# Opening a linear transformer inside a fused two-layer kernel: the first block projected ahead of the other three, routing's first products in between, and routing's chain of small operations spread over slots

## The chip, the cores and the metric

One Trainium2 chip, one of its cores. The metric is the device time of one execution in microseconds; before has three runs and one profiled execution. The engines are named PE (matmuls), DVE (vector), ACT (activations), POOL (GpSimd) and SP (issues most DMAs).

## What is computed

Two gated layers on x of shape (2, 1024, 128). The first multiplies a latent attention by a gate made of a fed-forward network in four-bit values. The second, which this change touches, runs two things on the same normalised tokens xn:

```
s = linear_transformer(xn)        # 6 layers, 16 heads of 8; tokens flipped in time first
for l in range(6):
    q, k, v = x @ Wq + bq, x @ Wk + bk, x @ Wv + bv
    a = causal_linear_attn(elu(q) + 1, elu(k) + 1, v)      # num / den, chunked cumulative sums
    y = layer_norm(x + a @ Wo + bo)
    x = layer_norm(y + gelu(y @ W1 + b1) @ W2 + b2)
g = silu(shared_swiglu(xn) + routed)                        # mixture of 32 experts, top 1
    logits = xn @ gate_w; expert = argmax; score = sigmoid(max)
    tokens times score are sorted by expert, each expert's SwiGLU runs on its tokens
out = x + s * g
```

## The kernel before, in words

The first layer ends at a barrier; after it `transformer_and_mixture` runs (L1014 on). Its 2048 tokens are four blocks of 512, and six layers of four blocks make 24 steps, numbered t = 4l + k. The order is written by hand, engine by engine, and kept by semaphores.

A **slot** (`slots`, L1792) works on several steps at once: i1 is being projected (q, k, features, values, transposed keys: `pe_project_q` L1204, `pe_project_k` L1209, `pe_values` L1217, `pe_keys` L1230), i2 attends (eight chunks of 64 tokens, L1253 to L1291), i3 leaves attention and goes up the feed-forward network, i4 comes down. `slot t` below is the one whose i2 is step t. A first call `slot(eng, (0, 0), None, None, None)` projects step 0 alone. Within a slot the loop over ch runs 0 to 8. In each chunk PE makes scores in two waves into the two banks `pa`; DVE multiplies them by the causal mask (`dve_chunk`, L1529, the "mask" of the texts); PE needs the masked result for the attention of that chunk and the free banks for the next one's scores. DVE's other work stands behind the mask of its chunk, in program order: `dve_values` (L1510), with the widened value bias (L1777) before it when a layer begins, is in chunk 5, and PE's keys (L1230, chunk 6) wait for it. ACT turns projections into features (L1408, L1410), copies the keys (L1427), makes 1/den (L1436, L1438) and the gelus (L1449).

**Routing** runs beside it: xn is turned (L1340), multiplied by the gate (L1348) into bank `pb[0]`, and DVE picks the best expert (`dve_route_top`, L1609 to L1614). `pe_route_counts` (L1356, L1357) counts tokens per tile and expert into `pb[0]` and `pb[1]`. In `dve_route` each operation is a **link**: it signals a semaphore, and DVE waits for it before the next. The links add up counts (L1623, L1626), round them to tiles (L1628 to L1634), and form each token's slot (L1636 to L1641). The table of experts comes from a comparison of 1,536 columns (L1643, in slot 2) and its sum (L1646, slot 3). Slot 1 uses `pb` for step 0's output, so PE waits there for `slots_done`.

**The opening** of before: PE flips blocks 0 and 1, turns xn, flips blocks 2 and 3, turns all four blocks, makes the gate product, and only then comes step 0's projection. SP loads the gate's and shared weights ahead of layer 0's.

## Time and profile before

| | us |
|---|---|
| three runs | 1277.8, 1282.17, 1282.35 (median 1282.17) |
| the profiled execution | 1279.28 |
| its span, first to last instruction | 1277.3 |
| PE busy | 1148.0 (90%) |
| DVE busy | 860.8 (67%) |
| ACT busy | 659.3 (52%) |
| POOL busy | 360.2 (28%) |
| mean granted clock of PE | 0.944 |

The granted clock is 1.0 when PE runs at 2.4 GHz and 0.5 at 1.2 GHz; a stretch's figure is the mean of the two. A busy share is an average over stages, and the time is decided by what the chain of waits passes through. In a row of the timeline the first two numbers are start and duration in microseconds, x is how many instructions were merged, and the bracket is how long the engine sat idle before and what released it. A row of fp32 matmuls counts two passes for one product.

### The profile page before, as it was taken

To read this page: it belongs to the slowest core of one execution; us is meant where nothing else is said; L and a number is where in the kernel's file an instruction comes from. 1 tells how busy PE (TensorE), PEld (TensorE's weight loads), DVE (VectorE), ACT (ScalarE), POOL (GpSimd) and SP (SyncE) were. 2 spreads that over 40 slices of the span, in tenths; PEclk is the share of its full clock that TensorE was granted. 3 is DMA by queue.
4 is the path that set the end of the run, shared out by engine and by line. 5 is a ranking of instruction groups with operands and counts; after the bars stand their busy time and mean duration, and the time that the engine had idled before them with its cause. 6 is when DMAs were issued, how large, how long until landed. Compare 5 with 4: busy or idle time off the path is not lost.

```text
span 1277.3 us, 36079 instructions
## 1 busy us (share of the span) xinstructions
PE 1148.0 (90%) x14934; PEld 692.6 (54%) x14934; DVE 860.8 (67%) x2196; ACT 659.3 (52%) x1190; POOL 360.2 (28%) x346
## 2 busy tenths in 40 slices
PE   5678898889898678998999999999999999999996
PEld 3333334434443344655665666566566656658894
DVE  4668878687777457776777667777766777754634
ACT  3136665565566445444564554555555545444542
POOL 2001101111112200343454333344333333431414
PEclk9669999998999877998999999999999999989999
DMA  3311034101000000000000000000000000034882
GB/s 112 121 40 40 17 115 138 40 1 40 3 1 3 19 20 2 5 11 8 24 12 11 17 15 9 4 20 9 2 6 17 9 4 19 3 117 145 246 279 74
DMA packets 53120, 56.71 MB, mean 44 GB/s; under 512 B 6017, under 2 KB 40029, under 8 KB 52957
## 3 DMA queue, kind: packets, MB, share of 16 engines
q1 hardware_dynamic: 51197, 52.08, 13.5%
q8 instruction: 118, 1.93, 0.6%
q0 software_dynamic: 1024, 2.10, 0.5%
q14 instruction: 45, 0.37, 0.1%
q10 hardware_dynamic: 736, 0.23, 0.1%
HBM read 42.56 MB, written 11.73 MB: 43 GB/s over the span
## 4 chain that ended last, share of the span: by engine, by line
PE 49%; DVE 7%; issue 3%; POOL 2%; ACT 2%; DMA 2%; SPq 0%; POOLq 0%; DVEq 0%; ACTq 0%
PE lt_pa L1253 10%; PE lt_pb L1323 7%; PE lt_pb L1332 7%; PE lt_pn L1273 5%; PE lt_pn L1269 3%; PE lt_pj L1868 2%; PE lt_pst L1291 2%; PE lt_pj L1237 2%; PE lt_pj L1230 2%; PE lt_pj L1217 2%; PE lt_pb L1313 2%; DVE lt_a_m L1529 1%; DMA moe_sorted_out<-lt_sum_space 1%; POOL lt_xs L2191 1%; PE lt_pb L1302 1%
## 5 line engine op out<-in xcount | busy, mean ns | idle before, releaser
L637 ACT ACTIVATE probs<-p 128x512 f32<-128x512 f32 (+3 forms) x384 | 178.8, 491 | 146.8 <-PE p L544 115.1
L662 DVE TENSOR_REDUCE rowmax<-p 128x2 f32<-128x256 f32 (+5 forms) x192 | 177.0, 953 | 66.8 <-PE p L528 66.0
L1529 DVE TENSOR_TENSOR lt_a_m<-lt_pa,g_tri_incl 128x512 f32<-128x512 f32 x192 | 132.6, 690 | 102.0 <-PE lt_pa L1253 101.3
L1253 PE MATMUL lt_pa<-lt_by_parity 32*64 32x128 f32 x3072 | 175.3, 298 | 14.4 <-DVE lt_a_m L1529 11.0
L1706 POOL TENSOR_TENSOR lt_rstd<-lt_rstd,g_minus_half 128x4 f32<-128x4 f32 x48 | 49.1, 1023 | 366.5 <-DVE lt_rstd L1569 366.5
L1253 PEld LDWEIGHTS lt_pa<-lt_by_parity 32*64 32x64 f32 x3072 | 80.4, 132 | 127.6 <-DVE lt_a_m L1529 56.2
L541 PE MATMUL p<-g_qpack,g_kpack 75*128 75x512 bf16 (+3 forms) x384 | 125.8, 341 | 16.3 <-ACT probs L637 8.0
L525 PE MATMUL p<-g_kpack,g_qpack 72*128 72x512 bf16 (+3 forms) x384 | 109.3, 359 | 16.4 <-DMA g_kpack<-parts_dram 8.1
L1323 PE MATMUL lt_pb<-lt_y_t,lt_w 128*128 128x512 f32 x192 | 102.5, 637 | 0.8 <-ACT g_attn L1449 0.8
L1408 ACT ACTIVATE lt_feature_space<-lt_pj,g_cols_neg 128x512 f32<-128x512 f32 x48 | 32.9, 686 | 128.1 <-PE lt_pj L1209 84.9
L541 PEld LDWEIGHTS p<-g_qpack,g_kpack 75*128 75x128 bf16 x384 | 37.5, 99 | 108.8 <-ACT probs L637 63.0
L1332 PEld LDWEIGHTS lt_pb<-lt_w,g_attn 128*128 128x128 f32 x768 | 89.4, 192 | 10.5 <-issue 10.5
L1332 PE MATMUL lt_pb<-lt_w,g_attn 128*128 128x128 f32 x768 | 89.6, 275 | 0.0
L1427 ACT ACTIVATE lt_by_parity<-lt_pj 64x512 f32<-64x512 f32 x96 | 56.6, 589 | 61.2 <-PE lt_pj L1230 60.1
L556 PE MATMUL po<-probs,v_now 128*32 128x512 f32 (+3 forms) x768 | 87.5, 524 | 0.3
L1273 PE MATMUL lt_pn<-lt_a_m,lt_by_parity 128*32 128x64 f32 x3072 | 84.3, 228 | 0.0
L1449 ACT ACTIVATE g_attn<-lt_pb,g_cols 128x512 f32<-128x512 f32 x96 | 63.8, 686 | 29.8 <-PE lt_pb L1323 29.5
L1552 DVE TENSOR_TENSOR lt_res<-lt_pb,lt_y_b 128x512 f32<-128x512 f32 x24 | 16.6, 691 | 85.9 <-PE lt_pb L1332 85.9
L1273 PEld LDWEIGHTS lt_pn<-lt_a_m,lt_by_parity 128*32 128x32 f32 x3072 | 52.7, 111 | 19.1 <-issue 3.3
L1443 ACT ACTIVATE lt_y_t<-lt_pb,g_cols 128x512 f32<-128x512 f32 x24 | 18.7, 777 | 82.3 <-PE lt_pb L1313 82.3
L525 PEld LDWEIGHTS p<-g_kpack,g_qpack 72*128 72x128 bf16 x384 | 35.5, 104 | 47.3 <-DVE rowmax L662 21.6
L528 PE MATMUL p<-g_mask_tok,g_ident 128*128 128x128 bf16 x256 | 59.2, 240 | 0.0
(317 smaller groups left out, 2267.9 us busy)
## 6 DMA issues: line engine op xcount, KB each, us to landing
lt_by_parity<-in_L_ffn_routed_w_dram SPq DMA_DIRECT2D x48, 384.0 KB, 4.0
g_qpack<-parts_dram SPq DMA_DIRECT2D x72, 64.0 KB
g_kpack<-parts_dram SPq DMA_DIRECT2D x72, 64.0 KB
moe_sorted_x<-g_zeros SPq DMA_DIRECT2D x6, 512.0 KB, 6.7
lt_w<-in_L_attn_W_dram SPq DMA_DIRECT2D x12, 256.0 KB, 2.6
lt_sum_space<-moe_sorted_x SPq DMA_DIRECT2D x24, 128.0 KB, 4.0
moe_sorted_out<-lt_sum_space SPq DMA_DIRECT2D x24, 128.0 KB, 4.1
parts_dram<-probs SPq DMA_DIRECT2D x6, 256.0 KB, 3.3
```

The lines of the kernel that those rows point to most:

```text
L525: last = pe.matmul(buf[:, bank, 0:w], q_at(i, h, qt * P, P, KROWS), k_at(i, h, lo, w, KROWS), start=True, stop=not diag)
L528: last = pe.matmul(buf[:, bank, w - P:w], g.ident16, g.mask_tok16, start=False, stop=True)
L541: last = pe.matmul(p2[n % 2][:, P * j:512], k_at(i, r, kt * P, P), q_at(i, r, 512 * q + P * j, 512 - P * j), start=True, stop=kt < 4 * q)
L556: last = pe.matmul(po[32 * r:32 * r + 32, P * j:512], v_now[i % 2][:, r, kt, :], probs[:, 4 * (s % 2) + r, P * j:512], start=kt == 0, stop ...
L637: act.activation(probs[:, 4 * (s % 2) + r, P * j:512], p2[n % 2][:, P * j:512], ACT.Exp).then_inc(exp_done, 1)
L662: dve.tensor_reduce(rowmax[:, h:h + n, qt], src, X, ALU.max).then_inc(sc1_reduced, 1)
L1253: last = pe.matmul(pa[64 * par:64 * par + 64, bank, P * slot:P * slot + P], k_t[k % 2][rows_, CH * ch:CH * ch + CH], qz[k % 2][rows_, par: ...
L1273: last = pe.matmul(out[32 * r:32 * r + 32, :], v_st[k % 2][:, ch, r, w, :], a_m[:, ch % 2, r % 2, r // 2, w, :], start=first and w == 0, s ...
L1323: pe.matmul(pb[c % 2][:, :], w1[:, P * c:P * c + P], y1_t[:, :], start=True, stop=True).then_inc(s.h_ready, 1)
L1332: last = pe.matmul(pb[0][:, P * j:P * j + P], h_t[:, c, P * j:P * j + P], w2[:, c, :], start=c == 0, stop=c == 3)
L1449: act.activation(h_t[:, c, :], pb[c % 2][:, :], ACT.Gelu, bias=g.cols[:, B1 + 4 * l + c:B1 + 4 * l + c + 1]).then_inc(s.gelu_done, 1)
L1529: dve.tensor_tensor(a_m[:, ch % 2, :, :, :, :].rearrange("p b s w i -> p b (s w) i"), pa[:, :, 0:VAR * CH].rearrange("p r (v i) -> p r v i ...
```

## The change

PE's opening is written out anew: two flips, block 0's turn, two flips, then at once step 0's q and k projection. Routing's turns, the turns of blocks 1 to 3 and the gate product stand in between its values and keys. The first, partial slot is gone; each engine has step 0's work written out. ACT starts with an exp of one column, and copies routing's turned tokens, which DVE did. SP loads layer 0's six weights first. `pe_route_counts` moves to the end of slot 0; ACT copies both banks of counts to SBUF (`n_earlier`, `n_tile`), PE waits for these copies and not for the finished slots, and DVE reads counts from SBUF. DVE's choice of the best expert goes to slot 0, chunks 2 to 6, the count chain to slot 1 (two links a chunk), the tile sums and ranks to slots 2 and 3, the comparison and its sum to slots 4 and 5. ACT's scores and copies go to slots 2 to 5 (four a slot), POOL's scatters to slots 6 to 13 (they were in 2 to 9).

```diff
+        flips = [pj[0], pj[1], pn, pst]
+        xn_banks = [pa[:, 0, :], pa[:, 1, :], pn, pst]
+
+        def pe_first_flip(pe, k):
+            for j in range(4):
+                n = TB * SEQ(k) + TB - 1 - (4 * HALF(k) + j)
+                last = pe.matmul(flips[k][:, P * j:P * j + P], g.rev, g.xn[:, n, :], start=True, stop=True)
+            last.then_inc(s.flip_ready, 1)
+
+        def pe_first_turn(pe, k):
+            pe.wait_ge(s.flip_kept, k + 1)
+            if k >= 2:
+                pe.wait_ge(s.xt_ready, k - 1)
+            for j in range(4):
+                last = pe.transpose(pb[k % 2][:, P * j:P * j + P], x_tok[:, k, j, :], g.ident)
+            last.then_inc(s.flip_turned, 1)
+
+        def pe_route_turn(pe, b):
+            if b >= 2:
+                pe.wait_ge(s.flip_kept, b + 1)
+            for j in range(4):
+                last = pe.transpose(xn_banks[b][:, P * j:P * j + P], g.xn[:, 4 * b + j, :], g.ident)
+            last.then_inc(r.xn_turned, 1)
...
             pe.wait_ge(r.small_in, 64)
-            pe.wait_ge(s.xt_ready, 4)
+            pe.wait_ge(s.xt_ready, 3)
...
             if i3 == (0, 0):
-                pe.wait_ge(r.slots_done, 1)
+                pe.wait_ge(r.counts_kept, 2)
...
+                if ch == 8 and i2 == (0, 0):
+                    pe_route_counts(pe)
...
+        def act_first_flip(act, k):
+            act.wait_ge(s.flip_ready, k + 1)
+            act.activation(x_tok[:, k, :, :].rearrange("p n c -> p (n c)"), flips[k][:, :], ACT.Copy).then_inc(s.flip_kept, 1)
+
+        def act_first_turned(act, k):
+            act.wait_ge(s.flip_turned, k + 1)
+            act.activation(x_t[:, k, :], pb[k % 2][:, :], ACT.Copy).then_inc(s.xt_ready, 1)
+
+        def act_xn_turned(act, b):
+            act.wait_ge(r.xn_turned, b + 1)
+            act.activation(xn_t[:, 512 * b:512 * b + 512], xn_banks[b][:, :], ACT.Copy).then_inc(r.xn_kept, 1)
+
         def act_route(act, t):
 
             if t == 0:
+                act.wait_ge(r.counts_ready, 1)
+                act.activation(n_earlier[:, :, :].rearrange("p a b -> p (a b)"), pb[0][:, :], ACT.Copy).then_inc(r.counts_kept, 1)
+                act.activation(n_tile[:, :, :].rearrange("p a b -> p (a b)"), pb[1][:, :], ACT.Copy).then_inc(r.counts_kept, 1)
+            if t == 2:
                 act.wait_ge(r.top_done, 1)
                 act.activation(score[:, :], top[:, :], ACT.Sigmoid).then_inc(r.score_done, 1)
                 act.wait_ge(r.score_done, 1)
-                for n in range(NT):
-                    last = act.activation(xs[:, n, :], g.xn[:, n, :], ACT.Copy, scale=score[:, n:n + 1])
-                last.then_inc(r.scaled, 1)
+            if 2 <= t < 6:
+                for n in range(4 * t - 8, 4 * t - 4):
+                    act.activation(xs[:, n, :], g.xn[:, n, :], ACT.Copy, scale=score[:, n:n + 1]).then_inc(r.scaled, 1)
...
+            if ch == 2:
+                dve.wait_ge(r.logits_ready, 1)
+                dve.wait_ge(r.iota_done, 4)
+                dve.tensor_reduce(top[:, :], logit, X, ALU.max).then_inc(r.top_done, 1)
+            if ch == 3:
+                dve.wait_ge(r.top_done, 1)
+                link(dve, dve.tensor_tensor(one_hot[:, :, :], logit, top[:, :].unsqueeze(2).to_broadcast(wide), ALU.is_equal))
+            if ch == 4:
+                link(dve, dve.tensor_tensor(one_hot[:, :, :], one_hot[:, :, :], place[:, :].unsqueeze(1).to_broadcast(wide), ALU.mult))
+            if ch == 5:
+                link(dve, dve.tensor_reduce(slot_f[:, :], one_hot[:, :, :], X, ALU.max))
+            if ch == 6:
+                dve.tensor_tensor(one_hot[:, :, :], one_hot[:, :, :], slot_f[:, :].unsqueeze(2).to_broadcast(wide),
+                                  ALU.is_equal).then_inc(r.one_hot_done, 1)
...
+            if t == 0:
+                dve_route_top(dve, ch)
+            if t == 1 and ch == 0:
+                dve.wait_ge(r.counts_kept, 2)
+                link(dve, dve.tensor_scalar(ahead[:, 0, :], n_tile[:, 0, :], 0.0, None, ALU.mult))
+            if t == 1 and ch < NCH:
+                for n in range(2 * ch, 2 * ch + 2):
+                    link(dve, dve.tensor_tensor(ahead[:, n + 1, :], ahead[:, n, :], n_tile[:, n, :], ALU.add))
...
+            if t == 2 and ch == 1:
...
+            if t == 2 and ch == 2:
...
+            if t == 2 and ch == 3:
                 link(dve, dve.tensor_copy(tiles_f[:, :], tiles_i[:, :]))
+            if t == 2 and ch == 4:
...
+            if t == 2 and ch == 6:
+                link(dve, dve.tensor_tensor(rank[:, :, :], n_earlier[:, :, :], ahead[:, 0:NT, :], ALU.add))
...
+            if t == 3 and ch == 1:
                 link(dve, dve.tensor_tensor(rank[:, :, :], rank[:, :, :], base[:, :].unsqueeze(1).to_broadcast(wide), ALU.add))
...
+            if t == 3 and ch == 3:
                 link(dve, dve.tensor_tensor(rank[:, :, :], rank[:, :, :], one_hot[:, :, :], ALU.mult))
...
+            if t == 3 and ch == 5:
                 link(dve, dve.tensor_reduce(slot_f[:, :], rank[:, :, :], X, ALU.add))
...
+            if t == 4 and ch == 5:
                 link(dve, dve.tensor_tensor(is_past[:, :, :], tiles_end[:, :].unsqueeze(1).to_broadcast(tall),
...
+            if t == 5 and ch == 5:
                 link(dve, dve.tensor_reduce(expert_f[:, :], is_past[:, :, :], X, ALU.add))
...
-            if t == 2:
+            if t == 6:
                 pool.wait_ge(r.slots_done, 1)
-                pool.wait_ge(r.scaled, 1)
+                pool.wait_ge(r.scaled, NT)
                 pool.wait_ge(g.slots_cleared, 16 * (NK // 8))
-            if 2 <= t < 10:
-                for n in range(2 * t - 4, 2 * t - 2):
+            if 6 <= t < 14:
...
-            slot(eng, (0, 0), None, None, None)
-            if eng_is_pe:
-                pe_route_counts(eng)
...
+                sp_layer(sp, 0)
...
-                for l in range(LAYERS):
+                for l in range(1, LAYERS):
...
+                pe_first_flip(pe, 0)
+                pe_first_flip(pe, 1)
+                pe_first_turn(pe, 0)
+                pe_first_flip(pe, 2)
+                pe_first_flip(pe, 3)
+                pe.wait_ge(s.flip_kept, 2)
+                pe_project_q(pe, 0, 0)
+                pe_project_k(pe, 0, 0)
+                pe_route_turn(pe, 0)
+                pe_route_turn(pe, 1)
+                pe_first_turn(pe, 1)
+                pe_route_turn(pe, 2)
+                pe_route_turn(pe, 3)
+                pe_values(pe, 0, 0)
+                pe_first_turn(pe, 2)
                 pe_route_gate(pe)
-                slots(pe_slot, pe, True)
+                pe_keys(pe, 0, 0)
+                pe_first_turn(pe, 3)
+                slots(pe_slot, pe)
...
+                act.activation(r_den[:, 0:1], g.ones[:, 0:1], ACT.Exp)
+                act_first_flip(act, 0)
+                act_first_flip(act, 1)
+                act_first_turned(act, 0)
+                act_first_flip(act, 2)
+                act_first_flip(act, 3)
+                act_feature(act, 0, 0, 0)
+                act_feature(act, 0, 0, 1)
+                act_xn_turned(act, 0)
+                act_xn_turned(act, 1)
+                mask_q(act, lambda o, i, m: act.activation(o, i, ACT.Copy, scale=m), 0, 0, ACT_VARS[0], s.qz_act)
+                act_first_turned(act, 1)
+                act_xn_turned(act, 2)
+                act_xn_turned(act, 3)
+                act_first_turned(act, 2)
+                act_keys(act, 0, 0)
+                act_first_turned(act, 3)
...
-                dve_route_top(dve)
+                mask = lambda o, i, m: dve.tensor_scalar(o, i, m, None, ALU.mult)
+                dve_elu(dve, 0, 0, 0)
+                dve_feature(dve, 0, 0, 0)
+                dve_elu(dve, 0, 0, 1)
+                dve_feature(dve, 0, 0, 1)
+                for v in DVE_VARS:
+                    mask_q(dve, mask, 0, 0, v, s.qz_dve)
+                dve_values(dve, 0, 0)
+                dve_sum_keys(dve, 0, 0)
+                dve_den(dve, 0, 0)
...
+                pool_slot(pool, (0, 0), None, None, None)
...
```

The first order shows PE from the start of `transformer_and_mixture` on, before. `lt_pj` holds flips and projections, `lt_pb` turns and gate logits.

```order
L2086 MATMUL lt_pj<-g_xn,g_rev 128x128 x8
L1340 MATMUL lt_pa<-g_ident,g_xn 128x128 x8
L1340 MATMUL lt_pn<-g_ident,g_xn 128x128 x4
L1340 MATMUL lt_pst<-g_ident,g_xn 128x128 x4
L2086 MATMUL lt_pj<-g_xn,g_rev 128x128 x8
L2095 MATMUL lt_pb<-g_ident,lt_x_tok 128x128 x16
L1348 MATMUL lt_pb<-lt_gate_w,lt_xn_t 128x32 x16
L1204 MATMUL lt_pj<-g_xn_t,lt_wq 128x512
L1209 MATMUL lt_pj<-g_xn_t,lt_wk 128x512
L1217 MATMUL lt_pj<-lt_wv,g_xn_t 64x64 x16
L1230 MATMUL lt_pj<-g_ident,lt_by_parity 64x128 x8
```

And now:

```order
L1345 MATMUL lt_pj<-g_xn,g_rev 128x128 x8
L1353 MATMUL lt_pb<-g_ident,lt_x_tok 128x128 x4
L1345 MATMUL lt_pn<-g_xn,g_rev 128x128 x4
L1345 MATMUL lt_pst<-g_xn,g_rev 128x128 x4
L1207 MATMUL lt_pj<-g_xn_t,lt_wq 128x512
L1212 MATMUL lt_pj<-g_xn_t,lt_wk 128x512
L1360 MATMUL lt_pa<-g_ident,g_xn 128x128 x8
L1353 MATMUL lt_pb<-g_ident,lt_x_tok 128x128 x4
L1360 MATMUL lt_pn<-g_ident,g_xn 128x128 x4
L1360 MATMUL lt_pst<-g_ident,g_xn 128x128 x4
L1220 MATMUL lt_pj<-lt_wv,g_xn_t 64x64 x16
L1353 MATMUL lt_pb<-g_ident,lt_x_tok 128x128 x4
```

The projections (L1204 and L1209, now L1207 and L1212) moved ahead of routing's turns, of three of the four block turns and of the gate product.

DVE in slot 0, before: mask, the first five operations of the count chain, the next chunk's mask, state, four links more, and elu.

```order
L1529 TENSOR_TENSOR lt_a_m<-lt_pa,g_tri_incl 128x512
L1623 TENSOR_SCALAR lt_ahead<-lt_pb 128x32
L1626 TENSOR_TENSOR lt_ahead<-lt_ahead,lt_pb 128x32 x4
L1529 TENSOR_TENSOR lt_a_m<-lt_pa,g_tri_incl 128x512
L1537 TENSOR_TENSOR lt_state<-lt_pst,g_quad_mask 128x32
L1626 TENSOR_TENSOR lt_ahead<-lt_ahead,lt_pb 128x32 x4
L1486 TENSOR_SCALAR lt_feature_space<-lt_feature_space 128x512
```

DVE in slot 0 now, chunks 1 to 3: in chunks 2 and 3 one wide operation of the choice of expert stands where four links stood, and in chunk 1 nothing.

```order
L1575 TENSOR_TENSOR lt_state<-lt_pst,g_quad_mask 128x32
L1524 TENSOR_SCALAR lt_feature_space<-lt_feature_space 128x512
L1567 TENSOR_TENSOR lt_a_m<-lt_pa,g_tri_incl 128x512
L1575 TENSOR_TENSOR lt_state<-lt_pst,g_quad_mask 128x32
L1644 TENSOR_REDUCE lt_top<-lt_pb 128x16
L1567 TENSOR_TENSOR lt_a_m<-lt_pa,g_tri_incl 128x512
L1575 TENSOR_TENSOR lt_state<-lt_pst,g_quad_mask 128x32
L1647 TENSOR_TENSOR lt_one_hot<-lt_pb,lt_top 128x512
```

The count chain moved one slot on, the 1,536-column comparison two. This is DVE in chunk 5 of slot 4 now: the comparison between the state (L1575) and the values (L1548).

```order
L1575 TENSOR_TENSOR lt_state<-lt_pst,g_quad_mask 128x32
L1688 TENSOR_TENSOR lt_is_past<-lt_tiles_end,lt_number 128x1536
L1548 TENSOR_TENSOR lt_by_parity<-lt_pj,lt_bv_now 64x32x2x8 x2
L1696 TENSOR_SCALAR lt_by_parity<-lt_by_parity,g_var_mask 128x512
L1567 TENSOR_TENSOR lt_a_m<-lt_pa,g_tri_incl 128x512
```

It stood in the same chunk of slot 2; nothing else changed around it.

## Rows read from the trace of the kernel before

**Rows 1.** Windows, one per stage: from:to, its us, then busy time per engine

```profile
core 0: us, PE busy (x) PEld busy (x) DVE busy (x) ACT busy (x) POOL busy (x), PEclk, DMA share, GB/s
441.90:472.15 30.25, 23.73 (x145) 17.94 (x145) 13.58 (x21) 12.63 (x19) 5.80 (x7) 0.73 0.14 40
472.15:498.35 26.20, 20.57 (x424) 12.07 (x423) 20.59 (x54) 10.75 (x18) 2.80 (x2) 0.83 0.01 3
498.35:524.70 26.35, 25.26 (x448) 13.91 (x442) 16.99 (x43) 17.23 (x31) 6.91 (x5) 0.90 0.01 2
524.70:556.00 31.30, 29.02 (x495) 17.97 (x494) 22.30 (x56) 15.18 (x20) 14.09 (x10) 0.95 0.04 13
556.00:589.75 33.75, 29.81 (x495) 18.48 (x495) 22.81 (x60) 15.18 (x20) 12.10 (x10) 0.90 0.02 6
589.75:617.20 27.45, 27.07 (x479) 17.16 (x478) 19.39 (x55) 15.07 (x20) 12.44 (x10) 1.00 0.03 10
786.15:816.30 30.15, 27.52 (x495) 17.45 (x494) 22.29 (x57) 15.07 (x20) 10.06 (x8) 1.00 0.01 2
```

**Rows 2.** The chain of waits through the opening: start us, us, what

```profile
441.94 3.75 PE lt_pj L2086 x16
...
452.42 3.87 PE lt_pb L1348 x32
456.29 1.88 PE lt_pj L1204 x2
...
458.90 1.28 ACT L1410
460.19 0.63 ACT lt_feature_space L1410
...
468.80 1.71 PE lt_pb L1356 x2
...
473.38 1.06 PE lt_pj L1237 x2
```

**Rows 3.** Timeline of the opening: start us, us, engine, line, operation

```profile
443.74 0.47 SPq L1784 DMA_DIRECT2D lt_wq<-in_L_attn_Wq_dram  x1
444.03 0.60 ACT L2110 ACTIVATE lt_x_tok<-lt_pj 128x512 f32<-128x512 f32 x1 [8.51 <-PE lt_pj L2086]
...
447.30 1.95 PE L2086 MATMUL lt_pj<-g_xn,g_rev 128*128 128x128 f32 x16
...
449.09 1.04 PE L2095 MATMUL lt_pb<-g_ident,lt_x_tok 128*128 128x128 f32 x8
...
463.75 1.50 DVE L1777 TENSOR_SCALAR lt_bv_now<-g_rows 64x512 f32<-64x512 f32 x2
465.36 1.41 DVE L1510 TENSOR_TENSOR lt_by_parity<-lt_pj,lt_bv_now 64x512 f32<-64x512 f32 x2
...
466.92 1.89 PE L1230 MATMUL lt_pj<-g_ident,lt_by_parity 128*64 128x128 f32 x8 [1.71 <-DVE lt_by_parity L1510]
...
467.99 2.41 ACT L1427 ACTIVATE lt_by_parity<-lt_pj 64x512 f32<-64x512 f32 x4 [4.05 <-PE lt_pj L1230]
```

**Rows 4.** Timeline, PE's keys in slots 2, 3 and 11

```profile
547.45 1.36 PE L1230 MATMUL lt_pj<-g_ident,lt_by_parity 128*64 128x128 f32 x8 [2.13 <-DVE lt_by_parity L1510]
...
580.43 1.89 PE L1230 MATMUL lt_pj<-g_ident,lt_by_parity 128*64 128x128 f32 x8 [3.80 <-DVE lt_by_parity L1510]
...
808.98 1.03 PE L1230 MATMUL lt_pj<-g_ident,lt_by_parity 128*64 128x128 f32 x8 [2.25 <-DVE lt_by_parity L1510]
```

**Rows 5.** Timeline, DVE's masks of chunks 3 and 4 in slot 5

```profile
630.42 0.69 DVE L1529 TENSOR_TENSOR lt_a_m<-lt_pa,g_tri_incl 128x512 f32<-128x512 f32 x1 [0.26 <-PE lt_pa L1253]
...
632.66 0.69 DVE L1529 TENSOR_TENSOR lt_a_m<-lt_pa,g_tri_incl 128x512 f32<-128x512 f32 x1 [0.39 <-PE lt_pa L1253]
```

**Rows 6.** Timeline of slot 0, routing's links on DVE and POOL's addition

```profile
477.26 0.84 DVE L1626 TENSOR_TENSOR lt_ahead<-lt_ahead,lt_pb 128x32 f32<-128x32 f32 x4
...
485.87 1.27 POOL L1768 TENSOR_TENSOR lt_x_b<-lt_x_tok,g_rows 128x512 f32<-128x512 f32 x1
...
485.97 1.21 DVE L1631 CAST lt_tiles_f<-lt_tiles_i 128x32 f32<-128x32 int32 x1
```

More of the change, by code:

```diff
@@ L1617, in dve_route @@
         def dve_route(dve, t, ch):
             wide, tall = [P, NT, E], [P, NK, E]
-            counts = pb[1][:, :].rearrange("p (n e) -> p n e", e=E)
-            if t == 0 and ch == 0:
-                dve.wait_ge(r.counts_ready, 1)
-                link(dve, dve.tensor_scalar(ahead[:, 0, :], counts[:, 0, :], 0.0, None, ALU.mult))
-            if t == 0 and ch < 4:
-                for n in range(4 * ch, 4 * ch + 4):
-                    link(dve, dve.tensor_tensor(ahead[:, n + 1, :], ahead[:, n, :], counts[:, n, :], ALU.add))
```

54 lines of the change are left out of this document (6 added, 48 removed).

## The prediction

> **What bounds the kernel now.** I first read the windows, one per stage of the second half [rows 1]. In a full slot of the transformer (the one from 589.75 us) PE is busy 27.07 of 27.45 us: PE sets the pace there. In the opening it is busy 23.73 of 30.25 us at a granted clock of 0.73, and in slot 0 20.57 of 26.20 us at 0.83. Slots 2 and 3 take 31.30 and 33.75 us, against 27.45 us for a plain full slot and 30.15 us for one that also widens the value bias (786.15 us). So the places with anything to give are the opening and slots 0 to 3.
>
> Next the chain of waits through the opening [rows 2]. PE flips all four blocks and turns everything, computes 16 gate products (32 passes, 3.87 us from 452.42), and only at 456.29 begins the first block's q projection. Behind it come relu, a load of the exponential's table (1.28 us), exp, relu, exp, elu, features, value bias, values, keys; then PE makes the counts (1.71 us twice, from 468.80), and the denominator product stands at 473.38. Last I read the timeline, for durations off that chain [rows 3], for what chunk 5 of slots 2 and 3 waits for [rows 4], for the room before DVE's mask in a full slot [rows 5], and for the small routing operations [rows 6].
>
> **The opening: about 10.2 us earlier.** I walk the new order with old durations, to the denominator product. Two flips, 3.75 us in the old chain, end near 445.7, block 0's turn (half of 1.04 us) near 446.2, two more flips (1.95 us) near 448.1. q and k then take about 1.0 us each at full clock, to 450.1; in the old opening q took 1.88 us at half clock [rows 2]. Their weights now lead SP's queue: q's was issued at 443.74 behind four others of 0.4 to 0.5 us each, now at 441.9. The gate and shared weights move behind six transfers, some 3 us later, and the gate product is not due before 455. ACT: relu, exp, relu, exp (an exp is 0.63 us, a relu about the same) end near 451.7, and the table load is no longer between them, since a one-column exp takes it at 441.9 while ACT has nothing else (it idled 8.51 us before its first copy). DVE's elu and features end near 453.1. Meanwhile PE turns routing's tokens and block 1 (five blocks at 0.52 us, 2.6 us), then makes values, until about 453.8. DVE: two masks (1.0), value bias (1.50), values (1.41), to 457.0. ACT: two copies, a mask, four copies, all of 0.6 to 0.7 us, to 456.0; the last of them lets PE start the gate product, 3.87 us to 459.9. So that product, which DVE's values hide only to 457.0, is what ends last. Keys take 1.03 us on PE at full clock [rows 4], ACT copies them in 2.41 us from the first half on, to about 463.0, and the denominator product starts near 463.1 to 463.2: 473.38 - 463.2 = 10.2 us. Bounds: 11.5 (values, not the gate product, end last: 457.0 to 459.9 is 2.9 us, of which half is regained) and 8 (PE falls to half clock in the 1.6 us it idles before the gate product, as it did in the old opening).
>
> Here one rule bears on the sum. The row shows the table load at 458.90 for 1.28 us and the next exp at 460.19, with nothing between [rows 2], so I take 1.28 us off. The Trainium skill (ScalarE: Activation LUTs, "What ACT_TABLE_LOAD costs") gives 1283 ns for the load and adds a drain of about 1380 ns, 2.66 us for every switch; by it the sum would be 1.4 us larger. The trace has the load and not the drain.
>
> **Slot 0: 0.4 us longer, from the denominator on.** It took 498.35 - 473.38 = 25.0 us. Its DVE loses the count chain, the tile sums and the ranks (some 9 us) and gets five operations of 0.69 us (3.5 us). A chunk with nothing between runs at 2.24 us (two masks at 630.42 and 632.66, [rows 5]): 8 x 2.24 = 18; for the chunks where DVE still has more than that (features, values, scan, each with a routing operation) I add 2.0; denominator and q 2.0; together 22. New at its end are the counts (3.4 us at half clock, 1.9 at full) and a wait: PE may begin slot 1 only when ACT has copied both count banks, 2 x 0.60 and two hand-offs, 1.45 us. Queued behind that wait on PE is the whole of slot 1. Sum 25.4. Bounds 23.5 and 27.5.
>
> **Slot 1: 1.6 us shorter.** 26.35 us at clock 0.90 is 5.3 us at half speed, worth 2.0 of the 2.65 us that the ratio gives. ACT's 16 score copies, which held up its denominator, go (0.3). Sixteen links of the count chain come in, two per chunk, 0.4 us each time (0.84 us for four [rows 6]). DVE idles 0.26 and 0.39 us before masks at chunks 3 and 4 of a full slot [rows 5], so most hide; I take 0.7 of 3.1 us.
>
> **Slots 2 and 3: 2.15 and 1.15 us shorter.** Gone from slot 2 is the comparison of 1,536 columns, behind which PE sat 2.13 us before the keys [rows 4]: 31.30 to 27.45. In come the tile sums in chunks 1 to 4 (0.5, 0.6, 0.2 to 1.2, 0.6 us) and one rank operation; less the idle shares above, 1.7 exposed: 29.15. Gone from slot 3 is the expert sum (PE sat 3.80 us before the keys, where 2.25 is usual in such a slot [rows 4]): 33.75 to 30.15. In come 0.69 us in chunks 1 and 3 and 0.9 in chunk 5, there in front of bias and values with no cover; with the clock likely to dip again, 2.45: 32.6. ACT's sigmoid, with its table load, and four score copies now stand behind slot 2's gelus, 2.7 us, ahead of slot 3's denominator; ACT has about 2 us of waiting there: 0.6 us longer. The three later groups of four copies, 1.2 us, hide in that waiting.
>
> **Slots 4 and 5: 3.1 and 2.7 us longer.** The comparison and the expert sum land here, in the same chunk 5 in front of values. Lowest is the bare wait of 2.1 us for each, highest what each cost at its old place, 3.85 and 3.6. Nothing cancels this: it is the old stall two slots on.
>
> **POOL.** Its 16 scatters (1.0 to 1.9 us each) go from slots 2 to 9 to slots 6 to 13. POOL is under half busy, and the experts' reads need the last only after slot 23: nothing. But routing's DVE operations now meet POOL's: a cast of 32 columns took 1.21 us beside a POOL addition, where a link of the same 32 columns takes 0.21 us [rows 6]. POOL was busy 2.80 us of slot 0, and is 6.9 to 14 us of slots 1 to 3. One exposed hold: 1.0 us. Bounds 0 and 4.
>
> **Sum.** -10.2 + 0.4 - 1.6 - 2.15 - 1.15 + 0.6 + 3.1 + 2.7 + 1.0 = -7.3 us. All later stages start relative to the slots, PE's program is one row, and the last weights are loaded on the last slots' signals, so it reaches the end. The profiled execution took 1279.28 us (span 1277.3), 2.9 under the median of 1282.17; the truth of both lies between, so I subtract from their middle, 1280.7: **1273.4 us**. About 0.5% (6.4 us) is what a measurement of this kernel tells from no change.
>
> **Rivals.**
> *A, as above* (0.43).
> *B, the slots give it back* (0.30). The spread puts routing behind nearly every mask, where DVE has 0.2 to 0.4 us of room, and holds by POOL are frequent. Half-way to the upper bounds of slots 0 to 5 and POOL: 4 us more, 1277.4 us. For it: the room in [rows 5] and the 1.21 us cast. Against: slots 0 and 1 do lose their worst piece. By itself: the Trainium skill (GPSIMD Engine Reference, "8. Key points") has GpSimd and VectorE sharing SBUF interfaces, with contention for DVE operations with two SBUF inputs; the count links read PSUM before and two SBUF tiles now, so by this rule they are exposed where they weren't. The cast fits it; no run here shows a link held.
> *C, slower: the clock stays low* (0.09). By their granted clocks the old opening had some 16 us at half speed and slot 0 some 9 [rows 1]. The new order has a wait before the gate product, one before the denominator, one at the counts, and mask waits between. Keys take 1.89 us low and 1.03 high [rows 3, 4]; a slot wholly at half clock would take about half as long again, 13 us. If one such slot comes on top of what was low before, 1273.4 + 13 = 1286 us. It decides from 60% of a slot (15 us) on. Against: slot 0 had the same mask waits all along and kept full speed for two thirds of its time.
> *D, the early projection doesn't start early* (0.05). If q's weights land or the flip copies end only at 452, q gains 4 us and not 8: 1277.4 us. Against: these loads land about 2 us after issue, so by 446.
> *E, better* (0.13). Values end last in the opening, POOL holds nothing, slots 4 and 5 pay the bare wait: -1.3, -1.0, -1.6 and 1 us from slot 0: 1268.5 us.
>
> **How the numbers follow.** The likeliest is A. Faster by over 0.5% is under 1275.8: 0.36 of A, all of E, 0.06 of B: 0.55. Slower is C, 0.09. The rest, 0.36, is within. The range takes A, E's centre, B and D and their bounds, and leaves out C and E's tail: 1266 to 1281 us.
>
> **What would show it.** Right: first q projection near 448 us, denominator product near 463, first slot boundary with PE idle about 1.5 us behind the counts, slot 2 under 30 us, slots 4 and 5 near 30. Wrong: gate product waiting for DVE or weights; half clock over more than 15 us from 455 on; PE waits on the mask in every chunk of slot 1; slots 4 and 5 at 27.5 (then I overpriced them) or masks of slots 1 to 3 late by over a microsecond.

## The result, and the profile after

The changed kernel took 1273.66 us (median of 4 runs, 1271.11 to 1275.23), the kernel before 1282.19 us (4 runs, 1277.8 to 1282.35): 0.994 of before, 95% interval 0.9913 to 0.9967. The forecast was 1273.4 us. The profiled execution took 1273.14 us (span 1271.4 us, before 1277.3), with PE busy 1140.7 us (1148.0), DVE 861.6 us (860.8) and a mean granted clock of 0.952 (0.944).

In later runs the same kernel came out at 0.997 (0.9946 to 0.9993, experiment 5). The two intervals share 0.9946 to 0.9967, a gain of 4 to 7 us.

First the windows of the changed kernel, one per stage, cut where [rows 1] are cut, at each block's first scores, with the same columns:

```profile
core 0: us, PE busy (x) PEld busy (x) DVE busy (x) ACT busy (x) POOL busy (x), PEclk, DMA share, GB/s
441.75:463.75 22.00, 20.40 (x141) 18.36 (x141) 7.54 (x12) 11.99 (x21) 6.07 (x7) 0.73 0.20 56
463.75:490.82 27.07, 22.20 (x427) 11.98 (x426) 16.09 (x32) 12.00 (x19) 2.81 (x2) 0.89 0.01 2
490.82:515.91 25.09, 23.02 (x442) 13.18 (x442) 20.27 (x58) 13.47 (x18) 6.35 (x5) 1.00 0.01 2
515.91:546.44 30.53, 29.17 (x495) 18.17 (x494) 23.34 (x63) 15.19 (x20) 10.06 (x8) 0.94 0.03 9
546.44:577.64 31.20, 27.70 (x496) 17.48 (x495) 23.99 (x61) 17.75 (x26) 10.18 (x8) 1.00 0.01 2
577.64:607.26 29.62, 27.12 (x480) 17.16 (x479) 22.14 (x56) 16.25 (x24) 11.19 (x8) 1.00 0.02 5
607.26:638.76 31.50, 28.59 (x479) 17.86 (x478) 22.08 (x58) 16.35 (x24) 9.89 (x8) 0.95 0.06 19
638.76:666.35 27.59, 27.45 (x495) 17.47 (x495) 19.47 (x55) 16.24 (x24) 12.70 (x10) 1.00 0.04 11
666.35:696.54 30.19, 27.55 (x495) 17.47 (x494) 22.30 (x57) 15.08 (x20) 12.59 (x10) 1.00 0.03 9
```

Slot by slot, against [rows 1]: the opening is 8.25 us shorter, slot 0 0.87 longer, slot 1 1.26 shorter, slot 2 0.77 shorter, slot 3 2.55 shorter, slot 4 2.17 longer and slot 5 4.05 longer (both against 27.45 us). Slot 7 is 1.20 us shorter, for another reason: before, it held a stretch at 1.2 GHz (31.39 us at a granted clock of 0.95), now it holds none. At slot 8 the changed kernel is 7.1 us ahead, after the last slot 6.8 us, at the end of its span 5.9 us; most of the missing 1.2 us went in the experts' stage.

The timeline of PE through the new opening, against [rows 2]:

```profile
454.98 6.28 PE L1368 MATMUL lt_pb<-lt_gate_w,lt_xn_t 128*128 128x32 f32 x32 [1.60 <-ACT g_xn_t L1479]
461.07 1.89 PE L1233 MATMUL lt_pj<-g_ident,lt_by_parity 128*64 128x128 f32 x8
462.76 1.06 PE L1353 MATMUL lt_pb<-g_ident,lt_x_tok 128*128 128x128 f32 x4
463.75 1.49 PE L1256 MATMUL lt_pa<-lt_by_parity 32*64 32x128 f32 x16
465.17 2.07 PE L1240 MATMUL lt_pj<-lt_qk_c,g_block_mask 128*128 128x512 f32 x2
```

The first q projection ran at 447.65 us, where the forecast said "near 448". The gate product waited for ACT's last copy, as forecast, and from there PE never idled up to the denominator product. But the gate product took 6.28 us, not 3.87 [rows 2], and keys, scores and denominator ran at 1.2 GHz as well (keys 1.89 us, and 1.03 at full clock [rows 4]).

The first slot boundary, on ACT and PE:

```profile
489.68 0.60 ACT L1489 ACTIVATE lt_n_earlier<-lt_pb 128x512 f32<-128x512 f32 x1 [3.29 <-PE lt_pb L1377]
490.18 0.59 ACT L1490 ACTIVATE lt_n_tile<-lt_pb 128x512 f32<-128x512 f32 x1
490.79 1.28 ACT L1458 ACT_TABLE_LOAD   x1
490.82 0.98 PE L1256 MATMUL lt_pa<-lt_by_parity 32*64 32x128 f32 x16 [1.18 <-ACT lt_n_tile L1490]
```

PE waits 1.18 us for the two copies and takes up the scores at once when they end.

### The profile page after: what moved, and what is told of

Its sections match the earlier page's. It is cut to its first block, busy times and chain, and to the rows that moved or that the text cites. A ratio compares the mean times of both kernels' runs of the same rounds, so it can differ in the third digit from the quotient of the medians.

```text
span 1271.4 us, 36091 instructions
## 1 busy us (share of the span) xinstructions
PE 1140.7 (90%) x14934; PEld 690.9 (54%) x14934; DVE 861.6 (68%) x2192; ACT 662.7 (52%) x1197; POOL 359.4 (28%) x346
## 4 chain that ended last, share of the span: by engine, by line
PE 46%; DVE 9%; issue 4%; POOL 2%; DMA 2%; ACT 1%; SPq 1%; POOLq 0%; DVEq 0%; ACTq 0%
PE lt_pa L1256 9%; PE lt_pb L1326 7%; PE lt_pb L1335 7%; PE lt_pn L1276 4%; PE lt_pn L1272 3%; PE lt_pj L1240 2%; PE lt_pj L1910 2%; DVE lt_a_m L1567 2%; PE lt_pst L1294 2%; PE lt_pj L1220 2%; PE lt_pb L1316 2%; DMA moe_sorted_out<-lt_sum_space 2%; PE lt_pj L1233 2%; DVE lt_xh L1628 1%; POOL lt_xs L2256 1%
## 5 line engine op out<-in xcount | busy, mean ns | idle before, releaser
L541 PE MATMUL p<-g_qpack,g_kpack 75*128 75x512 bf16 (+3 forms) x384 | 125.9, 342 | 16.3 <-ACT probs L637 8.1
```

Source lines behind the costliest of these rows:

```text
L541: last = pe.matmul(p2[n % 2][:, P * j:512], k_at(i, r, kt * P, P), q_at(i, r, 512 * q + P * j, 512 - P * j), start=True, stop=kt < 4 * q)
```

## Experiments

All were timed against the kernel before on the same chip (1 to 4, 5 to 8 and 9 to 12 on a chip each); the interval stands behind each ratio. Kernels of different chips are compared by their ratios. Diffs are against the changed kernel. For each profiled execution I measured two stretches on PE, which the kernels differ in: from the first flip to the first denominator product, and from there to the first scores of slot 8. The first is 31.37 us before and 23.42 us in the changed kernel, the second 230.3 and 231.4 us. The ratio tells of the whole kernel, a stretch tells where in it, and only for the one execution that was profiled.

**1. The opening alone.** The new order of the opening is kept; the choice of expert, the counts and the chain go back to their old slots.

```diff
-                if ch == 8 and i2 == (0, 0):
-                    pe_route_counts(pe)
...
+                pe.wait_ge(s.xt_ready, 4)
+                pe_route_counts(pe)
...
-            if t == 1 and ch < NCH:
-                for n in range(2 * ch, 2 * ch + 2):
...
+            if t == 0 and ch < 4:
+                for n in range(4 * ch, 4 * ch + 4):
...
+                for ch in range(2, 7):
+                    dve_route_top(dve, ch)
```

> The new opening with routing's chain where it was before: choice of expert and counts at the end of the opening, count chain, tile sums and ranks in slot 0, comparison and its sum in slots 2 and 3, 16 score copies in slot 0. My theory (the order of PE's work in the opening pays, the spreading nets almost nothing): the denominator product stood 8.1 us earlier in the changed kernel; the counts come back into the opening for 3.5 us, the slots are as before: 1282.2 - 8.1 + 3.5 = 1277.6 us. Rival 1 (the spreading pays, the opening little): 1280 or more. Rival 2 (the gain is less time at half clock): as the granted clock says, whatever the order: no gain where the mean clock is the 0.944 of before.

Measured: 1278.65 us, 1.0004 (0.9982 to 1.0026). A miss. The timeline of its PE shows the larger part of it:

```profile
461.21 2.07 PE L1376 MATMUL lt_pb<-lt_one_hot,lt_earlier 128*128 128x512 f32 x2 [1.41 <-ACT g_xn_t L1477]
463.08 1.92 PE L1377 MATMUL lt_pb<-lt_one_hot,g_ones 128*128 128x512 f32 x2
...
466.03 1.13 PE L1240 MATMUL lt_pj<-lt_qk_c,g_block_mask 128*128 128x512 f32 x2
```

The counts still stand ahead of the denominator, with a wait of 1.41 us, at 1.2 GHz. First flip to denominator is 28.28 us: 3.1 us won, not 8. These 3.1 us are not the clock: the stretch holds 17.4 us at 1.2 GHz, as before (17.3). That even they are missing from the total goes with the clock elsewhere: the mean granted clock of its twelve executions is 0.9433, that of the 29 of before beside them 0.9458. That is 6 us more at 1.2 GHz, worth some 2 us by the relation at the end of this document (an estimate). So the total alone would also fit both rivals; the stretch speaks against the second.

**2. The spread alone.** The old opening (four flips, routing's turns, all turns, the gate product, then slot 0 as a slot of its own), with the new places of choice, counts and chain.

```diff
-                pe_first_flip(pe, 0)
-                pe_first_flip(pe, 1)
-                pe_first_turn(pe, 0)
...
+                for k in range(4):
+                    pe_first_turn(pe, k)
                 pe_route_gate(pe)
-                pe_keys(pe, 0, 0)
-                pe_first_turn(pe, 3)
```

> The opening of before with the changed kernel's spreading (choice of expert in slot 0, counts at its end, then slots 1 to 5). My theory: the two counts products leave the opening (-3.5 us) and slots 0 to 7 together are 1.6 us longer, as in the changed kernel's trace: 1282.2 - 1.9 = 1280.3 us. Rival 1 (the spreading pays): 1276 or less.

Measured: 1281.7 us, 1.0026 (1.0005 to 1.0046). A miss too: slightly slower than before. Its first stretch is 29.08 us (2.3 won), its second 237.7 us (7.4 lost). The profiled execution, at 1292.94 us, is the slowest of the twelve, so the 7.4 us is more than this kernel usually loses. Slots 4 and 5 took some 31 us each here as well (q projections at 591.11, 622.17 and 653.82 us), and its profile has stretches at 1.2 GHz in later slots that the others lack. What the old order still costs is on its PE:

```profile
462.98 1.98 PE L1220 MATMUL lt_pj<-lt_wv,g_xn_t 128*64 128x64 f32 x32 [3.59 <-DVE lt_by_parity L1532]
466.67 1.89 PE L1233 MATMUL lt_pj<-g_ident,lt_by_parity 128*64 128x128 f32 x8 [1.71 <-DVE lt_by_parity L1548]
```

The two parts don't add up: 3.1 and 2.3 us in the opening are 5.4, and together they give 7.95. Each removes something the other leaves ahead of the same product.

**3. Routing's DVE work in chunk 0.** Every piece from slot 2 on goes to its slot's chunk 0; the ranks all go to slot 3.

```diff
-            if t == 2 and ch == 1:
+            if t == 2 and ch == 0:
...
-            if t == 3 and ch == 5:
+            if t == 3 and ch == 0:
...
-            if t == 4 and ch == 5:
+            if t == 4 and ch == 0:
...
-            if t == 5 and ch == 5:
+            if t == 5 and ch == 0:
```

> The changed kernel with routing's work of slots 2 to 5 all in chunk 0, where DVE waits for PE's down products (3.9 us in a full slot) before its residual: tile sums in slot 2, ranks in slot 3, comparison in slot 4, its sum in slot 5. My theory (what an operation costs depends on whether it stands where DVE has room, not on how long it is): slots 2 to 5 fall from 30.5, 31.2, 29.2, 31.5 us to the plain 27.5, 30.2, 27.5, 27.5: -9.8 us, 1264 us. Rival (DVE's total in a slot counts): 1273 us as the changed kernel.

Measured: 1261.58 us, 0.9867 (0.9839 to 0.9895), as expected. Slots 2 to 5 in its windows:

```profile
517.32:544.91 27.59, 27.45 (x495) 17.48 (x495) 20.65 (x62) 15.08 (x20) 10.45 (x8) 1.00 0.03 10
544.91:575.18 30.27, 27.63 (x496) 17.49 (x495) 25.20 (x62) 17.74 (x26) 10.30 (x8) 1.00 0.01 2
575.18:602.67 27.49, 27.07 (x480) 17.18 (x479) 20.95 (x56) 16.24 (x24) 10.41 (x8) 1.00 0.02 5
602.67:630.10 27.43, 27.07 (x479) 17.17 (x479) 21.39 (x58) 16.23 (x24) 10.46 (x8) 1.00 0.08 22
```

All four take what a plain slot takes (27.45 us, or 30.15 with the value bias), together 112.8 us for 122.8, with the same operations on DVE (busy 88.2 us in the four, 91.6 in the changed kernel). Some 2 of these 10 us are the clock: the changed kernel's trace has one stretch of 3.4 us at 1.2 GHz in slot 2 and one in slot 5, this one has none, and slot 7 of before, with one, took 31.39 us for 30.19. Whether those two are owed to the waits isn't shown. The timelines of DVE show where the rest comes from. In the changed kernel, slot 4:

```profile
583.28 0.69 DVE L1590 TENSOR_TENSOR lt_res<-lt_pb,lt_y_b 128x512 f32<-128x512 f32 x1 [3.90 <-PE lt_pb L1335]
...
596.43 2.22 DVE L1688 TENSOR_TENSOR lt_is_past<-lt_tiles_end,lt_number 128x1536 f32<-128x1536 f32 x1
598.68 1.41 DVE L1548 TENSOR_TENSOR lt_by_parity<-lt_pj,lt_bv_now 64x512 f32<-64x512 f32 x2
```

and its PE, waiting for the values behind that comparison:

```profile
600.24 1.03 PE L1233 MATMUL lt_pj<-g_ident,lt_by_parity 128*64 128x128 f32 x8 [2.14 <-DVE lt_by_parity L1548]
```

With the comparison in chunk 0:

```profile
576.84 1.75 DVE L1688 TENSOR_TENSOR lt_is_past<-lt_tiles_end,lt_number 128x1536 f32<-128x1536 f32 x1
580.88 0.69 DVE L1590 TENSOR_TENSOR lt_res<-lt_pb,lt_y_b 128x512 f32<-128x512 f32 x1 [2.30 <-issue]
```

At the head of each slot from slot 2 on DVE waits 3.90 us for PE's down products. The comparison fits into that wait with 2.30 us to spare, and nobody waits for it. In chunk 5 the same instruction stands ahead of the values, for which PE has no other work.

**4. The gate product behind the keys.**

```diff
-                pe_route_gate(pe)
                 pe_keys(pe, 0, 0)
+                pe_route_gate(pe)
```

> The changed kernel with step 0's keys ahead of the gate product. My theory, read from the changed trace (PE has no idle time from the gate product's start at 454.98 to the denominator at 465.24, so it is PE's own amount of work at half clock that counts): keys can't start before DVE's values at 455.9, so PE idles 1 us more: 1274.6 us, nothing gained. Rival (the forecast's wording: the gate product ends last because keys are queued behind it): keys 5 us earlier, 3 us gained, 1270.7 us.

Measured: 1275.34 us, 0.9966 (0.9946 to 0.9986). No gain on the changed kernel's 0.997 below, as the theory had it: the product took 6.81 us behind the keys and stands ahead of the denominator all the same (first stretch 25.35 us, 1.9 us longer, where the theory had 1).

**5. The changed kernel once more**, beside the next three.

> The changed kernel, unaltered, beside the others on one chip. Its opening alone came out at 1.0004 of before and its spread alone at 1.0026; read as a sum they would leave nothing of the gain. Theory (the two parts need each other: with the opening alone PE still makes the counts and waits for DVE's choice of expert ahead of the denominator, with the spread alone the old flips and turns still stand ahead of it, and the gain needs both gone): 0.994 again, within 0.991 to 0.997. Rival (the first ratio came from a slow draw of before): 0.998 to 1.003.

Measured: 1274.65 us (12 runs, 1269.43 to 1277.19), 0.997 (0.9946 to 0.9993). The gain is real and smaller than first measured. Its first stretch is again 23.41 us. Its second is 235.1 us, not 231.4: this execution has five stretches of 3.4 us at 1.2 GHz from slot 0 on, where the first had two. So a good part of the scatter between executions is PE's clock in the slots.

**6. The gate product in slot 0.** Four of its sixteen products in each of chunks 0 to 3, the choice of expert in chunks 4 to 8.

```diff
+                if ch < 4 and i2 == (0, 0):
+                    pe_route_gate(pe, ch)
...
-            if ch == 2:
+            if ch == 4:
                 dve.wait_ge(r.logits_ready, 1)
...
-                pe_route_gate(pe)
                 pe_keys(pe, 0, 0)
```

> Against the changed kernel: the gate product leaves the opening and is made by fours in slot 0's chunks 0 to 3; the choice of expert moves two chunks on. Theory (the gate product, 6.28 us at 454.98 us, is what the opening ends on, with DVE's work done by 457.9 us and then idle for 7.42 us): from the first flip to the denominator product 23.4 us becomes 18 to 19.5 us; slot 0 gets 1 us of products that lie in PE's waits for the masks, and 1 us because the counts now stand behind a choice made later; total 3 to 4.5 us below the changed kernel. Rival (ACT's key copies and DVE's values set the denominator anyway, or slot 0 is full): 0 to 1 us below.

Measured: 1278.32 us, 0.999 (0.9958 to 1.0022): a miss, 3.7 us slower than the changed kernel by the medians, though the intervals overlap. The step itself is as the theory had it: the first stretch is 18.09 us. Part of it was given back in slot 0, which PE's timeline shows:

```profile
453.92 1.89 PE L1233 MATMUL lt_pj<-g_ident,lt_by_parity 128*64 128x128 f32 x8 [2.67 <-DVE lt_by_parity L1552]
...
482.13 2.07 PE L1378 MATMUL lt_pb<-lt_one_hot,lt_earlier 128*128 128x512 f32 x2 [1.68 <-DVE lt_one_hot L1657]
484.00 1.91 PE L1379 MATMUL lt_pb<-lt_one_hot,g_ones 128*128 128x512 f32 x2
```

PE waits 1.68 us for the choice in chunk 8, and makes the counts at 1.2 GHz (3.8 us, 2.0 in the changed kernel). The rest goes with the clock: the twelve executions ran from a span of 1267.0 us at a mean granted clock of 0.955 to one of 1282.8 us at 0.941. Why the clock falls more often here I can't say from one trace.

**7. The gate product with fillers.**

```diff
+                if n % 4 == 1:
+                    pe.matmul(pb[1][:, :], g.ident, x_tok[:, 0, :, :].rearrange("p n c -> p (n c)"), start=True, stop=True)
```

> Against the changed kernel: after the 2nd, 6th, 10th and 14th of the gate's products of 32 columns stands an added product of 512 columns whose result nobody reads. Theory 1 (the clock falls to 1.2 GHz because many products of 32 columns keep PE's array little used): the clock stays at 2.4 GHz, gate product with fillers 3.87 + 4 x 0.85 = 7.3 us, keys 1.03 us and not 1.89, denominator and q 1.1 and not 2.0 each: 1 to 2.5 us below the changed kernel. Theory 2 (the clock falls for what went before, the wait of 1.60 us at the head or the earlier gaps, whatever the columns): low clock stays, the fillers cost 3.4 to 6 us and the rest stays as it was: 3 to 6 us above.

Measured: 1281.07 us, 1.0028 (1.0001 to 1.0054), 6.4 us above the changed kernel. PE's timeline:

```profile
455.27 2.05 PE L1370 MATMUL lt_pb<-lt_x_tok,g_ident 128*128 128x512 f32 x2
457.12 1.75 PE L1368 MATMUL lt_pb<-lt_gate_w,lt_xn_t 128*128 128x32 f32 x8
...
464.66 1.83 PE L1233 MATMUL lt_pj<-g_ident,lt_by_parity 128*64 128x128 f32 x8
```

Four wide products between the narrow ones did not keep the clock up or shorten the stretch of 13.7 us at 1.2 GHz, which began at 452.6 us, 0.8 us into the gate product: theory 1 falls. Theory 2 has the sign, and nearly the size (3 to 6 us). It is not thereby shown what does make the clock fall.

**8. The wait for the counts' copies, later.**

```diff
-            if i3 == (0, 0):
-                pe.wait_ge(r.counts_kept, 2)
...
+                if ch == 1 and i3 == (0, 0):
+                    pe.wait_ge(r.counts_kept, 2)
                 if ch == 1 and i3:
                     pe_out(pe, *i3)
```

> Against the changed kernel: PE's wait for the two copies of the counts stands not ahead of slot 1 but ahead of the first product that writes one of their banks, in chunk 1. Theory (the wait of 1.18 us at 490.82 us keeps scores back that need neither bank): the idle time before slot 1's first scores goes to 0.2 us or less, and 1.0 to 1.4 us come off the total. Rival (the masks of slot 1 wait for DVE anyway, which starts its count chain at the same copies): the idle time moves to the first mask, 0 to 0.3 us off the total.

Measured: 1277.27 us, 0.9993 (0.9965 to 1.0022). A miss in the total, though the place behaves as the theory said:

```profile
488.48 0.98 PE L1256 MATMUL lt_pa<-lt_by_parity 32*64 32x128 f32 x16
489.39 1.12 PE L1240 MATMUL lt_pj<-lt_qk_c,g_block_mask 128*128 128x512 f32 x2
```

The idle time is gone; from the first denominator product to the second it is 25.19 us, and 26.57 in the changed kernel. Slot 1 gives back some 0.4 us. The total doesn't show the remaining 1 us; its mean granted clock is 0.9468, against 0.9509 in experiment 5.

**9. No early table load.**

```diff
-                act.activation(r_den[:, 0:1], g.ones[:, 0:1], ACT.Exp)
```

> Against the changed kernel: the one-column exp at the head of ACT's opening, which loads the exponential's table while ACT is idle, is taken out. Theory by the trace (the load is a row of 1.28 us and the next exp stands right behind it, nothing more): between the first relu and the first exp of block 0 stands a load of 1.28 us, ACT's chain and with it the gate product start 1.3 us later, first flip to denominator product 23.4 us becomes 24.7 us, total 1.3 us above the changed kernel. By the rule of the Trainium skill (ScalarE: Activation LUTs, What ACT_TABLE_LOAD costs: 1283 ns and a drain of about 1380 ns): 26.1 us, total 2.66 us above.

Measured: 1273.89 us, 0.9963 (0.9939 to 0.9987). A miss for both figures: nothing lost against the changed kernel (0.997 in experiment 5, on another chip), and the first stretch is shorter, 22.31 us. ACT's timeline:

```profile
448.27 1.28 ACT L1432 ACT_TABLE_LOAD   x1
449.56 0.63 ACT L1432 ACTIVATE lt_feature_space<-lt_feature_space 128x512 f32<-128x512 f32 x1
450.10 0.67 ACT L1430 ACTIVATE lt_feature_space<-lt_pj,g_cols_neg 128x512 f32<-128x512 f32 x1
```

and PE's:

```profile
455.11 4.03 PE L1368 MATMUL lt_pb<-lt_gate_w,lt_xn_t 128*128 128x32 f32 x32 [1.88 <-ACT g_xn_t L1479]
458.95 1.90 PE L1233 MATMUL lt_pj<-g_ident,lt_by_parity 128*64 128x128 f32 x8
462.60 1.12 PE L1240 MATMUL lt_pj<-lt_qk_c,g_block_mask 128*128 128x512 f32 x2
```

The load stands in the chain again and the gate product begins later after the first flip (14.8 us, 13.2 in the changed kernel), but it takes 4.03 us, because the stretch at 1.2 GHz came 4 us later, near its end, and was 3.4 us long, not 13.7. Why it was shorter isn't shown. So the 1.28 us that the preload takes off ACT's chain brought nothing to the end.

**10 to 12. Combinations**, all on experiment 3: with the wait of 8; with the gate product of 6, the choice in chunks 4 (two steps), 5, 6 and 7; and with both.

```diff
-            if ch == 2:
+            if ch == 4:
...
-            if ch == 6:
+            if ch == 7:
```

> The kernel with all of routing's DVE pieces in chunk 0 (0.9867 of before, slots 2 to 5 at 27.59, 30.26, 27.49 and 27.44 us) and PE's wait for the counts' copies moved to the first product that needs the bank. Theory (1.2 us of idle PE saved, and few stretches of low clock as in the first kernel): 0.986 of before, slot 1's scores with no idle time ahead. Rival (the moved wait is what brought the scattered times of 1267 to 1284 us of the run on it alone): again times up to 1275 us and a low clock of over 130 us in half of them.

> The kernel with routing's pieces in chunk 0, and the gate product by fours in slot 0's chunks 0 to 3, with the choice of expert in chunks 4 to 7, so that it is made before PE asks for it (with it in 4 to 8, PE waited 1.68 us ahead of the counts). Theory: first flip to denominator product 18.1 us (23.4), slot 0 27 us from there (25.65), so 3.5 to 4 us below the kernel with the pieces in chunk 0 alone: 0.984 of before. Rival (the low clock only moves from the gate product into the counts and slot 1, 3.4 us each way): at most 1.5 us below, 0.9855 or more.

> All three: routing's pieces in chunk 0, the gate product in slot 0's first chunks, the wait for the counts' copies at the first product that needs the bank. Theory (the three save at different places, so their savings add): 1.2 us below the kernel without the moved wait, 0.983 of before, the fastest of all. Rival (less waiting at one place only brings PE sooner to the next wait for DVE's masks, and the low clock comes back in slot 1): no faster than the kernel with the pieces in chunk 0 alone, 0.9865.

Measured: the wait 1264.57 us, 0.9878 (0.9848 to 0.9908); the gate product **1256.03 us, 0.982 (0.979 to 0.985)**; both 1260.72 us, 0.9851 (0.9824 to 0.9878). Windows of the second, opening and slots 0 and 1:

```profile
438.13:455.08 16.95, 14.27 (x108) 12.24 (x109) 7.54 (x12) 11.95 (x21) 6.06 (x7) 0.80 0.26 72
455.08:482.18 27.10, 23.34 (x459) 15.17 (x458) 16.05 (x32) 12.00 (x19) 2.80 (x2) 0.99 0.01 3
482.18:508.64 26.46, 24.57 (x442) 13.87 (x442) 20.37 (x58) 13.57 (x18) 6.34 (x5) 0.94 0.01 2
```

Expected were 0.986, 0.984 and 0.983, each within the measured interval; by the medians only the gate product came out faster than the kernel that it was added to. With it the first stretch is 18.06 us, the second 223.0 us (experiment 3: 23.40 and 221.2), so 3.5 us better there. Slot 0 takes in the sixteen gate products and the counts behind a choice made in time, in 27.10 us at a clock of 0.99; the changed kernel's takes 27.07 with the counts but without the gate products, at 0.89. Of the six executions the longest span is 1260.0 us, with a mean granted clock of 0.9595 over all six, the highest of any kernel here (experiment 3: 0.9545).

The moved wait helps in none of its three pairs (8 against 5, 10 against 3, 12 against 11): with it the ratio is 0.1 to 0.3% higher, though PE's idle time of 1.18 us is gone each time. Each pair alone is within its intervals, and 8 and 5, and 12 and 11, shared a chip while 10 and 3 did not. The mean granted clocks are lower with it in all three (0.9468 against 0.9509, 0.9517 against 0.9545, 0.9547 against 0.9595). That the clock takes the saving back fits these numbers; what in the moved wait would lower it stays open.

## Why the prediction was right, point by point

The total, 1273.4 against 1273.66 us, is nearer than the terms are: the opening gained 2.1 us less than forecast, slots 3 and 7 gained 3.2 us more, and that they cancel is luck. Of the signs of being right, the first q projection, the idle time behind the counts and slot 4 came as forecast. The denominator product at 465.24 us (for 463), slot 2 at 30.53 us (for under 30) and slot 5 at 31.50 us (for near 30) did not.

- **The opening, -10.2.** 8.1 measured at the denominator product (473.38 to 465.24 us). The order of events holds: q where it was forecast, gate product ended last, DVE done earlier (457.9 us). The mis-sized term is the gate product, 6.28 us for 3.87, and keys at 1.89 us for 1.03: PE fell to 1.2 GHz at 455.8 us. In size this is the bound of 8 that the text gave, and it should have been the value taken, since the old opening had shown the fall at the same distance from its first flip, near 14.0 us in both. The text had the moment wrong: the clock fell not in the idle 1.60 us but 0.8 us after them, and in the old opening at 455.9 us, near the end of the gate product, not in an idle stretch.
- **What makes the opening shorter.** The text put the whole gain on the reordering. Experiments 1 and 2 show 3.1 us for it alone and 2.3 us for moving choice and counts alone; the rest needs both. Less time at 1.2 GHz is the smaller part: 13.2 us in the first stretch for 17.3 before, worth at most half of the difference, 2.1 of 7.95 us. "PE makes the counts" stood in the text as part of the old opening, and their removal was counted, but it was not named as half of the cause.
- **The table load, -1.28.** The row was right against the rule on the time ACT spends: in experiment 9 the load is 1.28 us and the next exp begins 0.01 us behind it. The Trainium skill (ScalarE: Activation LUTs, "What ACT_TABLE_LOAD costs") adds a drain of about 1380 ns; no run here shows one at this place. But the step from ACT's time to the total failed: taking the load out of the chain gained nothing measurable.
- **Slot 0, +0.4.** +0.6 measured from the denominator on (25.58 us to slot 1's scores), with 1.18 us of idle PE, for a forecast of 1.45 with the hand-offs.
- **Slot 1, -1.6.** -1.26. It ran wholly at 2.4 GHz, as assumed, and the holds by POOL are in it.
- **Slots 2 and 3, -2.15 and -0.55.** -0.77 and -2.55. In slot 2 a term was missing: 1.22 us of PE idle ahead of a turn at 535.60 us, which waits for DVE's normalized tokens behind the tile sums; and a stretch at 1.2 GHz. Slot 3 had none of the dips that the forecast allowed 2.45 us for together with the exposed operations (in experiment 5 it had one, and took 32.39 us); ACT's sigmoid cost nothing that shows.
- **Slots 4 and 5, +3.1 and +2.7.** +2.17 and +4.05, sum 6.2 for 5.8. In slot 4 the bare wait of 2.14 us was all, the lower bound. In slot 5 the keys waited 2.55 us and a stretch at 1.2 GHz lies on them. The mechanism, the old stall two slots on, is shown by experiment 3, which removes all of it.
- **POOL, +1.0.** The holds are there, two in slot 1 where one was counted on. DVE and POOL of slot 1:

```profile
505.95 1.11 DVE L1666 TENSOR_TENSOR lt_ahead<-lt_ahead,lt_n_tile 128x32 f32<-128x32 f32 x2
...
509.89 1.40 DVE L1666 TENSOR_TENSOR lt_ahead<-lt_ahead,lt_n_tile 128x32 f32<-128x32 f32 x2
```

```profile
505.51 1.27 POOL L1770 TENSOR_TENSOR lt_y_b<-lt_xh,g_rows 128x512 f32<-128x512 f32 x1 [2.48 <-DVE lt_xh L1628]
...
509.74 1.26 POOL L1813 TENSOR_TENSOR lt_x_b<-lt_x_tok,g_rows 128x512 f32<-128x512 f32 x1
```

  A pair of links takes about 0.4 us otherwise ([rows 6]: 0.84 us for four); each of these two pairs ran beside a POOL addition that began just before it, and the longest single link took 1.17 us. That agrees with the Trainium skill (GPSIMD Engine Reference, "8. Key points") on instructions with two SBUF inputs, which the links became by this change. The cast that the forecast took to fit it (1.21 us beside a POOL addition, [rows 6]) has one SBUF input, so two inputs are not what it shares with the links; the same cast took 0.17 us in the changed kernel, apart from such an addition. The 1.7 us did not show in the slot's total: -1.26 us, for -0.6 with the 1.0 in it.
- **Rivals.** B's give-back is what happened in slots 2 and 5, but slot 3 and the clock of slot 7 paid for it. C, the low clock, came in the opening (13.7 us in a piece) and not as a whole slot. D is ruled out by q at 447.65 us.
- **The base, and the clock.** The sum was taken from 1280.7 us, between profiled run and median; the gain first measured is 8.5 us from the medians and 5.9 us from the two spans, and the sum of -7.3 lies between. In the later runs it is 4.0 us, and the interval there ends at 6.9: the forecast gain of 7.3 us was too large. Before itself came out at 1278.4 to 1279.0 us there, so the base was some 2 us high as well, and the two errors cancel in part in the total of 1274.65 us. A part of each gain is which execution had how many stretches at 1.2 GHz: the mean granted clock is 0.9509 for the changed kernel's twelve executions and 0.9457 for before's 35. That is 13 us less at 1.2 GHz, by the relation below as much as the whole 4.0 us. How much of the total is the order of work and how much the clock stays open; in the first stretch the order is the larger part.

## What to carry to other kernels

When side work must go into a pipelined loop, look on its engine's timeline for the longest wait in each turn of the loop and put all of it there in one piece, rather than thin everywhere: here sixteen operations of routing cost about 10 us spread over chunks 1 to 6 (some 2 of them at a lower clock), and nothing in chunk 0, where DVE waited 3.90 us. Before crediting one half of a change with a gain, ask what the other half leaves standing in front of the same instruction. And where the engine's clock moves, a saving of 1 us of waiting may not reach the total.
